# A feature-interaction and top-MLP kernel: one planned order for all work, and top-layer outputs made 512 columns at a time

**Trace summary.** One profiled execution on the slowest core, in us unless ns is written; L12 is line 12 of the kernel. 1 busy time (PEld: TensorE's weight loads), 2 busy tenths in 40 slices (PEclk: granted clock), 3 DMA queues, 4 the chain that ended last, 5 costly groups with the idle time before them and its releaser, 6 DMA issues. The chain is left out here.

```text
span 806.2 us, 16169 instructions
## 1 busy us (share of the span) xinstructions
PE 766.1 (95%) x4468; PEld 320.4 (40%) x4468; DVE 647.4 (80%) x769; ACT 606.5 (75%) x4620; POOL 572.8 (71%) x628
## 2 busy tenths in 40 slices
PE   2888889999999999999999999999999999999998
PEld 1556434334433333333334443343333443334333
DVE  1677577899987778999987888888888899999950
ACT  1657395898948769998967869879795779788822
POOL 6777777777777777777777777777777727786820
PEclk9999999999999999999999999999999999999999
DMA  5861221211222121111222121111132100100010
GB/s 130 238 226 35 47 47 27 47 28 27 49 54 54 27 54 27 27 27 27 57 54 54 27 54 27 27 27 28 28 81 53 28 3 0 28 2 1 2 28 1
DMA packets 27435, 36.45 MB, mean 45 GB/s; under 512 B 10608, under 2 KB 13856, under 8 KB 27344
## 3 DMA queue, kind: packets, MB, share of 16 engines
q0 software_dynamic: 16384, 16.81, 11.5%
q1 hardware_dynamic: 10672, 18.50, 7.7%
q10 hardware_dynamic: 288, 0.10, 0.1%
HBM read 26.97 MB, written 0.01 MB: 33 GB/s over the span
## 5 line engine op out<-in xcount | busy, mean ns | idle before, releaser
L849 ACT ACTIVATE cprods<-cprods 128x64 f32<-128x64 f32 x2236 | 535.4, 244 | 26.2 <-DVE cprods L955 25.5
L849 ACT ACTIVATION_READ_ACCUMULATOR cprods<-cprods 128x1 f32 x2236 | 425.4, 190 | 0.0
L579 POOL DMA_INDIRECT raw<-in_tbl,idx x352 | 332.9, 946 | 108.2 <-issue 105.2
L946 DVE TENSOR_TENSOR prods<-left,x 128x1024 f32<-128x1024 f32 (+2 forms) x328 | 314.1, 983 | 70.4 <-PE left L665 59.2
L664 PE MATMUL left<-x,w 64*128 64x512 f32 (+2 forms) x656 | 276.5, 523 | 5.8 <-DVE cprods L955 4.6
L665 PE MATMUL left<-x,w 64*128 64x512 f32 (+2 forms) x656 | 276.8, 524 | 0.0
L955 DVE TENSOR_TENSOR cprods<-left,kept 128x1024 f32<-128x1024 f32 x192 | 233.1, 1218 | 50.6 <-PE left L679 46.0
L678 PE MATMUL left<-w,x 64*128 64x512 f32 x384 | 207.3, 624 | 8.6 <-DVE cprods L955 7.0
L679 PE MATMUL left<-w,x 64*128 64x512 f32 x384 | 207.9, 626 | 0.0
L579 POOL DMA_INDIRECT kept<-in_tbl,idx x160 | 151.5, 947 | 51.9 <-issue 48.5
L664 PEld LDWEIGHTS left<-x,w 64*128 64x128 f32 x656 | 107.1, 188 | 146.0 <-issue 71.5
(11 more groups left out here) (47 smaller groups left out, 397.0 us busy)
## 6 DMA issues: line engine op xcount, KB each, us to landing
mixed<-x SPq DMA_DIRECT2D x48, 128.0 KB
raw<-in_tbl,idx POOLq DMA_INDIRECT x352
w<-in_w_pairs SPq DMA_DIRECT2D x5, 768.0 KB, 7.2
kept<-in_tbl,idx POOLq DMA_INDIRECT x160, 2.5
mixed<-x SPq DMA_DIRECT2D x16, 96.0 KB
w<-in_w_pairs SPq DMA_DIRECT2D x2, 640.0 KB, 5.2
w<-in_w_top SPq DMA_DIRECT2D x1, 1024.0 KB
w<-in_w_pairs SPq DMA_DIRECT2D x2, 448.0 KB, 3.4
```

The costliest lines, as they stand in the source:

```text
L579: pool.indirect_dma_start(rows, None, tables[2 * n + h], bass.IndirectOffsetOnAxis(ap=idx[:, i:i + 1], axis=0),).then_inc(landed, 16)
L849: last = nc.scalar.activation(one, one, ACT.Copy, accum_out=cz[:, c:c + 1])
L946: nc.vector.tensor_tensor(prods_both(q, wide), left_both(u, wide), by, ALU.mult).then_inc(prods_ready, 1)
```

**Timings so far.**

- time, median of 3 runs: 806.95 us (806.71 to 807.29)
- profiled execution: 807.99 us, span 806.2 us
- TensorE (PE) busy: 766.1 us, 95%
- VectorE (DVE) busy: 647.4 us, 80%
- ScalarE (ACT) busy: 606.5 us, 75%
- GpSimd (POOL) busy: 572.8 us, 71%
- granted TensorE clock, mean: 0.996
- TensorE waiting at the transpose for gathered rows `kept`: 13.6 us in 4 waits
- TensorE waiting at cross steps for VectorE's cross products: 7.0 us in 10 waits
- TensorE waiting at near steps for VectorE's cross products: 4.6 us in 6 waits

**Reference program.**

```python
e = jnp.stack([tbl_0[ids[:, 0]], ..., tbl_31[ids[:, 31]]], axis=1)   # 2048 x 32 x 64
xi, xj = e[:, idx_i, :], e[:, idx_j, :]                              # 496 pairs, i < j
left = jnp.einsum('bpd,pde->bpe', xi, W)                             # W: 496 x 64 x 64
z = jnp.sum(left * xj, axis=-1)                                      # 2048 x 496
h = jnp.concatenate([z, dense_ctx], axis=1)                          # 2048 x 512
h = jnp.maximum(h @ W_top1 + b_top1, 0.0)                            # 512 -> 512
h = jnp.maximum(h @ W_top2 + b_top2, 0.0)                            # 512 -> 256
y = h @ W_top3                                                       # 256 -> 1
```

**Change tried.** The function `schedule` is written anew around estimates of when each engine is free. It charges TensorE for changing from one kind of work to another, and it keeps a variable `behind`, the time by which VectorE trails TensorE. Before each step it decides in a loop whether sums, the transpose of the fourth chunk, a top piece or a turn goes in, from `behind`, from how late each of them is and from whether the bank `side` is free by its estimate. A burst of sums is no longer tied to every fourth near step: up to eight near products may wait for theirs. The three kinds of step are chosen by which is most behind its share of the block. VectorE's sums of cross products get their own places in the order. In the blocks of 512 samples ahead of the last, each top output is made in one run of 512 columns instead of two of 256. The functions that issue matmuls, multiplies and sums are the same, and so is the count of steps.

```diff
-PARTS = [2 if WIDE[t] == BANK and t < BLOCKS - 1 else 1 for t in range(BLOCKS)]
+PARTS = [1] * BLOCKS
...
-    return EARLY_SEGS if t == LAST and k < EARLY else ACT_SEGS
+    return ACT_SEGS if t < LAST else EARLY_SEGS if k < EARLY else LATE_SEGS
+def TURN_BY(t, i):
+    return PAIRS * (t + (i + 8) / STEPS[t]) + 2
...
+    def change(to):
+        nonlocal pe, kind
+        if kind != to:
+            pe += {"x": 0.16, "z": 0.12}.get(to, 0.2)
+        kind = to
...
+    def take(wide):
+        nonlocal act, side
+        act = max(act, pe + 0.1) + 0.2 + wide / 1200
+        side = act + 0.1
...
+    def sum_act(where, part, most):
         nonlocal act
-        while to_sum and (len(to_sum) > most or max(act, to_sum[0][2]) < pe):
-            t, k, done = to_sum.pop(0)
-            act = max(act, done + 0.1) + 0.245 * act_segs(t, k)
-            acc_done.append(act)
-            sums.setdefault(where, []).append((t, k))
+        while for_act and (len(for_act) > most or max(act, for_act[0][2]) < pe):
+            t, k, done = for_act.pop(0)
+            act = max(act, done + 0.1) + 0.241 * act_segs(t, k) + 0.05
+            act_done.append(act)
+            act_sums.setdefault(where + (part,), []).append((t, k))
+    def sum_dve(where, most, until):
+        nonlocal dve
+        while for_dve:
+            t, k = for_dve[0]
+            cost = (64 * (SEGS - act_segs(t, k)) + 60) / 960
+            if len(for_dve) <= most and dve + cost > until:
+                break
+            dve += cost
+            dve_sums.setdefault(where, []).append(for_dve.pop(0))
+    def sums(where):
+        nonlocal pe, bursts
+        t = max(v for v in range(BLOCKS) if NSTART[v] <= BURST * bursts)
+        b = bursts - NSTART[t] // BURST
+        if CHUNK_END[t][1] == 2 * b:
+            sum_act(where, 0, sum(c >= (t, (8 - KEPT) * SUBS[t]) for c in [c[:2] for c in for_act]))
+            sum_dve(where, sum(c >= (t, (8 - KEPT) * SUBS[t]) for c in for_dve), 0)
+            pe += 0.9
+        jobs.setdefault(where, []).append(("sums", (t, b)))
+        pe = max(pe, near_done[BURST * bursts + 3] + 0.1)
+        change("z")
+        pe += 1.706 * WIDE[t] / BANK
+        bursts += 1
+        if 2 * b + 2 in CHUNK_END[t]:
+            take(WIDE[t])
...
         def make(where):
-            nonlocal pe, act
-            pieces.setdefault(where, []).append(todo.pop(0))
-            pe += max(3.412 * WIDE[t - 1] / PARTS[t - 1] / BANK, 1.5) + 0.4
-            act = max(act, pe) + 0.2 + WIDE[t - 1] / PARTS[t - 1] / 1200
+            nonlocal pe
+            o, h = todo.pop(0)
+            jobs.setdefault(where, []).append(("piece", (t - 1, o, h)))
+            pe = max(pe, side)
+            change("top")
+            pe += max(3.43 * WIDE[t - 1] / PARTS[t - 1] / BANK, 1.5) if o < MLPS - 1 else 0.43
+            take(WIDE[t - 1] / PARTS[t - 1])
         def may_turn():
             g = len(turned)
-            if g >= BLOCKS * PAIRS:
+            if g >= BLOCKS * PAIRS or g // PAIRS > t + 1 or pe < landed[g] + AHEAD:
                 return False
-            ahead = 1 if t < 2 else 7
-            if g // PAIRS == t:
-                return pe > landed[g] + ahead
             n = g % PAIRS
-            free = near > last_near[n]
-            return g // PAIRS == t + 1 and free and (n < KEPT or far >= (n - KEPT + 1) * SUBS[t]) \
-                and len(here) > last.get(n, 0) + 3 and pe > landed[g] + ahead
+            return g // PAIRS == t or near > last_near[n] and len(here) > last.get(n, 0) + 3 \
+                and (n < KEPT or far >= (n - KEPT + 1) * SUBS[t])
...
+            while True:
+                behind = dve - pe
+                pending = NSTART[t] + near - BURST * bursts
+                may_sum = pending >= BURST and near_done[BURST * bursts + 3] < pe + 0.3
+                late = pending - 5 if may_sum and t else -9
+                made = len(PIECES[t - 1]) - len(todo)
+                slow = (i + 4) * (len(PIECES[t - 1]) + 0.5) / STEPS[t] - made if todo and crossed and side <= pe else -9
+                if pending >= PSLOTS and can_near or late >= 0 and behind > 2.2 - 0.5 * late and late >= slow:
+                    if may_turn() and side <= pe:
+                        turn(where)
+                    sums(where)
+                elif not crossed and bursts >= NSTART[t] // BURST and side <= pe \
+                        and len(act_done) >= CSTART[t] and act_done[CSTART[t] - 1] < pe:
+                    sum_dve(where, sum(c[0] == t for c in for_dve), 0)
+                    jobs.setdefault(where, []).append(("fourth", t - 1))
+                    change("x")
+                    pe += 0.112 * SUBS[t - 1]
+                    take(WIDE[t - 1])
+                    crossed = True
+                elif slow > 0 and behind > 2.2 - 0.7 * slow or slow > 2:
+                    make(where)
+                elif may_turn() and side <= pe and behind > 1.5 and len(turned) < TURN_BY(t, i):
+                    turn(where)
+                else:
+                    break
+            sum_act(where, 1, CSLOTS)
             u = len(left_done)
-            if u >= RING:
-                pe = max(pe, left_done[u - RING])
-            if can_near and not (can_far and due) and not can_mirror:
+            change("prod")
+            if u >= RING and left_done[u - RING] + 0.1 > pe:
+                pe = left_done[u - RING] + 0.2
+            start, k = max(dve, pe + 0.96), CSTART[t] + far
+            choice = [(near_by - near, "near")] if can_near else []
+            if can_far and (k < CSLOTS or len(act_done) > k - CSLOTS and act_done[k - CSLOTS] + 0.1 <= start):
+                choice.append((far_by - far, "far"))
+            if can_mirror and (mirror < MSLOTS or folded[(mirror - MSLOTS) // 2] + 0.1 <= start):
+                choice.append((mirror_by - mirror, "mirror"))
+            what = max(choice)[1] if choice else "far" if can_far else "mirror"
...
-            if here[-1] >= NEARS[t] or near % BURST:
-                continue
-            b = near // BURST - 1
-            since = 0
-            dve += reduce
-            waiting, reduce = 0, 0
-            if may_turn():
-                turn((t, i, 2))
-            if b == 0:
-                sum_up((t, i), 0)
-            pe += 1.706 * WIDE[t if b else max(t - 1, 0)] / BANK + 0.38
-            if not crossed:
-                cross[t, i, 3] = True
-                crossed = True
-                pe += 0.7
...
             for t in range(BLOCKS):
                 for i, k in enumerate(ORDER[t]):
-                    for place in range(2):
-                        serve((t, i, place))
+                    serve((t, i))
                     if k >= NEARS[t] + CROSSES[t]:
                         mirror(t, k - NEARS[t] - CROSSES[t])
                     elif k >= NEARS[t]:
                         cross(t, k - NEARS[t])
                     else:
                         near(t, k)
-                    if k >= NEARS[t] or k % BURST != BURST - 1:
-                        serve((t, i, 3))
-                        continue
-                    serve((t, i, 2))
-                    b = k // BURST
-                    for r in range(2 * b - 2, 2 * b):
-                        if r >= 0:
-                            reduce(t, r)
-                        elif t >= 1:
-                            reduce(t - 1, r + ROUNDS[t - 1])
-                    serve((t, i, 3))
             finish(BLOCKS - 1)
...
-                    if k >= NEARS[t] or k % BURST != BURST - 1:
-                        sum_up((t, i))
-                        serve((t, i, 3))
-                        continue
-                    b = k // BURST
-                    serve((t, i, 2))
-                    sum_up((t, i))
-                    if b == 0 and t >= 1:
-                        take_z(t - 1, SUMMED - 1)
-                    elif 2 * b in CHUNK_END[t][:2]:
-                        take_z(t, CHUNK_END[t].index(2 * b))
-                    serve((t, i, 3))
+                for i in range(STEPS[t]):
+                    sum_up((t, i, 0))
+                    serve((t, i))
+                    sum_up((t, i, 1))
             t = BLOCKS - 1
-            sum_up((BLOCKS, 0))
+            sum_up((BLOCKS, 0, 1))
...
-                for k in ORDER[t]:
+                for i, k in enumerate(ORDER[t]):
+                    for v, c in DVE_SUMS.get((t, i), []):
+                        sum_cross(v, c)
                     if k < NEARS[t]:
                         near(t, k)
                     elif k >= NEARS[t] + CROSSES[t]:
                         mirror(t, k - NEARS[t] - CROSSES[t])
                     else:
-                        if len(later) == CSLOTS:
-                            while later:
-                                sum_cross(*later.pop(0))
                         cross(t, k - NEARS[t])
-                        later.append((t, k - NEARS[t]))
-                    if k < NEARS[t] and k % BURST == BURST - 1:
```

(251 more changed lines are left out.)

3 lines of the change are left out of this document (removed).

**Effect.** Change in run time: +1.5%.

The changed kernel takes 819.53 us (819.38 to 820.90) against 807.12 us for the kernel before in the same comparison: ratio 1.0152, 95% interval 1.014 to 1.0164. It is 12.4 us slower; forecast were 792 us and a range up to 804.

The account below looks back on a forecast made before the run. TensorE was taken to bound most of the span, held up by VectorE through three shared double banks, with the start bound by gathers. 807 - 5 - 7 - 5 + 2 = 792 us, range 781 to 804.

Parts of the forecast that it names:

- Fewer visits to the side bank win 5 us: Top outputs in two blocks: a visit costs 0.4 us beyond its columns, and 12 of 24 visits go, winning 5 us.
- The planned order wins 12 us of waits, less 2 for more changes of kind: TensorE's waits: placing sums and top pieces by VectorE's backlog wins 7 us, hidden waits 5; extra changes give back about 2.
- half of the idle time of two stretches: TensorE plainly idle 8.0 us in 60 to 160 us and 6.5 in 525 to 760; about half, 7 us, won.
- 20 hidden waits: TensorE's steps that wait for VectorE: 5 us won on perhaps 20 hidden waits of 0.27 us.
- A whole output starves VectorE, 822 us: 12 whole outputs each cost VectorE about 1.7 us beyond three banks' cover: 20 us against 5 gained; slower had chance 0.11.
- the 10 us net that the order was to win: The planned order's gains of 7 and 5 us in TensorE's waits, less about 2 us for extra changes of kind.
- TensorE has more work than VectorE in those blocks, so that VectorE catches up: The two blocks with whole outputs: the prediction's reason for holding the 822 us case less likely.

**Why the prediction was wrong.**

The changed kernel is 12.4 us slower than the one before (819.5 against 807.1 us), and the main cause is that top outputs are made whole. With halves put back and the planner left as it is in the change, the time was 805.6 us, 14 us less. With whole outputs alone put into the old order, the sequence of steps unchanged, it was 815.5 us, 8.3 more than before. With VectorE's near and cross multiplies cut to half their columns in the kernel before and in that one, whole outputs no longer cost anything: 793.4 us against 794.9 with halves. So the loss of 8.3 us hangs on how much VectorE has to do.

**Fewer visits to the side bank win 5 us.** The price of a visit held. A half output occupies TensorE for 0.4 us beyond its columns, counting the slower first step behind it, and a whole one for about the same: 3.63 us from its start to the next step's, for 3.41 us of columns. The 5 us as a gain of the kernel were not seen: where VectorE had time to spare, whole outputs won 1.5 us, and elsewhere a larger loss covers them.

**The planned order wins 12 us of waits, less 2 for more changes of kind.** This term failed by itself, whatever the outputs. The new planner with half outputs won 1.6 us (ratio 0.9977, 0.9967 to 0.9986). I had taken half of the idle time of two stretches and a guess of 20 hidden waits as winnable, without asking what ended each wait. The fifth block did gain 3.1 us (175.7 against 178.8) and the tail 2.1. The third block lost 2.5 us, and waits of transposes for gathered rows grew from 15.8 us in 6 waits to 20.3 in 7: that order turns rows sooner after they are expected. Whether a later turn would have kept the gain wasn't tried.

**A whole output starves VectorE, 822 us.** The prediction named this as the strongest way to the other side, gave slower a chance of 0.11, and put it aside. It is what happened, and putting it aside is the step that failed. The 822 us left out the 10 us net that the order was to win; with them it would have said 812. Its reading of one event was exact: 0.94 us idle behind a half plus 1.7 us of longer run is 2.64, and the old order with whole outputs showed 2.65 and 2.69. Its sum was off, since each whole output also spares VectorE two idle times of 0.94 us. By these figures about 0.8 us an output is left, 9 us for 12 and not 20; VectorE's idle time in the fourth block grew from 27.6 to 31.2 us for six outputs.

The reason for putting it aside was wrong: "TensorE has more work than VectorE in those blocks, so that VectorE catches up". Over the block TensorE has more, but not in each interval from one burst of sums to the next. In an interval of seven steps without an output VectorE needs seven multiplies at 1.13 us and three sums in 1.06, 9.0 us, while TensorE gets through the same in 8.65 when VectorE is light. The interval takes 9.44, so VectorE sets the pace. One with a whole output takes 12.56 us, and 12.48 when VectorE is light: there TensorE sets the pace and VectorE idles. With a half output an interval takes 10.8 us with either VectorE, again at TensorE's pace. In the kernel before, twelve intervals of the fourth block hold such a half; whole outputs put the same work into six, and leave more intervals in which VectorE is the slower one. Three double banks carry at most three steps of products across, so VectorE can't work ahead for the long interval, nor make it up in the short one. The Trainium skill's page "PSUM — Partial Sum Buffer", section "Specifications (TRN2)", gives 8 banks a partition of 512 float32 values each. By that the three double banks, the sum bank and the side bank are all of them, and the kernel's own tiles add up to the same 8; no run here went beyond them.

**What misled after the result.** Six cross steps in a row at the end of the changed kernel's fourth block, 2.86 us apart at ScalarE's pace, hold the longest waits of TensorE for VectorE in that block. The planner puts a cross step off while ScalarE, by its estimate, hasn't freed a slot, and so had six of them left for the end. With a rule that spreads them out again the time was 820.6 us, unchanged, and the block took 195.3 us instead of 195.5. This doesn't acquit them: the last twelve steps fell from 22.7 to 15.1 us, while the steps ahead of them grew from 172.8 to 180.2, and VectorE's waits for ScalarE in the block rose from 7.1 to 11.4 us. The changed kernel's sequence of that block, put into the old order with half outputs, cost 19 us: 7.7 in the block itself, and 7.5 in one wait for ScalarE at a transpose with a fixed place.

**Open.** Whole outputs cost 8.3 us in the old order and 14 in the new, and the new order, planned again for halves, differs from the changed kernel's in its last two blocks. How much of the further 6 us is starvation and how much the sequence that the planner chose because of it was not separated. Rows of the fourth block point to the sequence: 7.1 of the 8.5 us that it gained from halves lie in the last twelve steps, where the changed kernel has its six cross steps and a granted clock of 0.85.

**What to carry to other kernels.**

Where two engines are coupled through a short ring and both are at 80% busy or more, don't compare their totals: compare them in each interval between two lumps of other work, and ask whether the ring covers the longest lump. Cutting a lump in two costs a fixed switch (here 0.4 us), and is right as long as the consumer would otherwise stand idle for longer and sets the pace elsewhere. When an edit takes the longest waits away and the time stays, compare the stretches: the waits may have moved, and then the edit says nothing of what they cost.

**What the runs showed of the hardware that was not expected.**

VectorE's multiply of 1024 float32 elements a partition, a record of 1.22 us, costs 1.13 us from start to start in a row; cut to 512 elements it has a record of 0.69 us. Cutting 158.9 us of VectorE's work in the fourth block to 101.3 shortened that block only from 186.5 to 183.8 us, so with half outputs TensorE had already been the limit there; the same cut with whole outputs shortened it from 189.4 to 182.5.
